# A four-layer transformer block on one core: a score bias folded into the key matrix, and the experts' gated product moved to VectorE

### What does this kernel compute?

```python
def _layernorm(x, axis=-1, eps=1e-05):
    m = jnp.mean(x, axis=axis, keepdims=True)
    v = jnp.var(x, axis=axis, keepdims=True)
    return (x - m) / jnp.sqrt(v + eps)

# layer 0, cross attention: 16 heads of 64, 64 context rows, q = layernorm(x)
q_h = (q @ Wq.T + bq).reshape(bz, len_q, N_HEADS, D_K).transpose(0, 2, 1, 3)
k_h = (k @ Wk.T + bk).reshape(bz, len_k, N_HEADS, D_K).transpose(0, 2, 1, 3)
scores = jnp.einsum('bhqd,bhkd->bhqk', q_h, k_h) / jnp.sqrt(jnp.float32(D_K))
scores = jnp.where(att_mask[:, None, None, :], jnp.float32(-1000000000.0), scores)
attn = jax.nn.softmax(scores, axis=-1)
...
# layer 3, feed-forward: 8 experts of width 352, the best 2 weighted by w_te
g = jnp.einsum('th,eih->tei', x, gate_w)
u = jnp.einsum('th,eih->tei', x, up_w)
h = jax.nn.silu(g) * u
y = jnp.einsum('tei,ehi,te->th', h, down_w, w_te)
```

### What was edited?

Two things are rebuilt, and all four orders are new.

The layer norm of layer 0 makes rows whose mean is zero, so the last feature is minus the sum of the others. The last column of each query weight row is subtracted from the other 127 (GpSimd, at the start), the normed tile keeps 127 features, and its 128th is set to 1. The freed column of the query weights takes bq, and the mask is added to the last row of M0 by a one-row product when M0 is made. The separate bias, its split, its transposes and its two products a score tile go.

The experts' unit: ScalarE's copy of the up half goes, and the product moves from GpSimd to VectorE, which reads the up half from PSUM. The bank is free for the next use after VectorE's product, where before it was after ScalarE's copy.

```diff
 ORDER = {
...
-            pool.memset(prod[:, 2048:2560], 0.0).then_inc(memsets, 1)
+            pool.memset(last_row[0:1, 0:D - 1], 0.0).then_inc(memsets, 1)
+            pool.memset(last_row[0:1, D - 1:D], 1.0).then_inc(memsets, 1)
+            for w in batches:
+                pool.memset(w.XH[:, :, D - 1:D], 1.0).then_inc(memsets, 1)
...
+            wq = part(wa_sb, WA, "Wq").rearrange("p (c d) -> p c d", d=D)
+            pool.wait_ge(ld_wq, 16)
+            pool.tensor_tensor(wq[:, :, 0:D - 1], wq[:, :, 0:D - 1], wq[:, :, D - 1:D].to_broadcast([P, NC8, D - 1]),
+                               ALU.subtract).then_inc(wq_ready, 1)
+            pool.wait_ge(wq_ready, 1)
+            pool.wait_ge(ld_cols, 16)
+            pool.tensor_scalar(wq[:, :, D - 1], part(cols_sb, COLS, "bq0"), 0.0, None, ALU.add).then_inc(wq_ready, 1)
...
-                        m = CHUNKS[u % 3][1]
-                        yield
-                        pool.wait_ge(*act_out.at(n, "silu", 2 * u + 2))
-                        pool.tensor_tensor(w.HT[u % 6][0:m, :], w.HT[u % 6][0:m, :], w.SG[u % 2][0:m, :],
-                                           ALU.mult).then_inc(*pool_out.mark(n, "h"))
+                        continue
...
                     act.activation(w.SG[u % 2][0:m, :], slot_bank(n, "up", u)[0:m, 0:256],
                                    ACT.Silu).then_inc(*act_out.mark(n, "silu"))
-                    if u >= 4 and u % 3 == 1:
-                        act.wait_ge(*pe_side.at(n, "y", u // 3))
-                    copy(w.HT[u % 6][0:m, :], slot_bank(n, "up", u)[0:m, 256:512]).then_inc(*act_out.mark(n, "silu"))
...
-                    count_prep(dve.tensor_copy(hi, v))
-                    settle_prep()
-                    count_prep(dve.tensor_tensor(r1, v, hi, ALU.subtract))
...
-                    dve.tensor_scalar(w.XH[:, s, :], w.X[:, s, :], w.mv[:, s, 0:1], w.rs[:, s:s + 1],
+                    dve.tensor_scalar(w.XH[:, s, 0:d], w.X[:, s, 0:d], w.mv[:, s, 0:1], w.rs[:, s:s + 1],
...
+                        dve.wait_ge(*act_out.at(n, "silu", u + 1))
+                        if u >= 4 and u % 3 == 1:
+                            dve.wait_ge(*pe_side.at(n, "y", u // 3))
+                        dve.tensor_tensor(w.HT[u % 6][0:m, :], w.SG[u % 2][0:m, :], slot_bank(n, "up", u)[0:m, 256:512],
+                                          ALU.mult).then_inc(*dve_out.mark(n, "h"))
...
+                        pe.matmul(bank[:, 0:(B - 1) * P], last_row[0:1, :],
+                                  m0row[0:1, 1:B, :, :].rearrange("p b q k -> p (b q k)"), start=True, stop=False)
                         mm = pe.matmul(bank[:, 0:(B - 1) * P], W["Wq"][:, c * P:(c + 1) * P],
-                                       KVbd[:, c, 1:B, :].rearrange("p b k -> p (b k)"), start=True, stop=True)
+                                       KVbd[:, c, 1:B, :].rearrange("p b k -> p (b k)"), start=False, stop=True)
...
-                elif kind == "b0":
-                    pe.wait_ge(ld_cols, 16)
...
-                    for b in range(1) if c == 0 else range(1, B):
-                        for cc in range(NC8):
-                            mm = pe.matmul(bank[:, b * NC8 + cc:b * NC8 + cc + 1], KVbd[:, cc, b, :],
-                                           part(cols_sb, COLS, "bq0")[:, cc:cc + 1], start=True, stop=True)
...
                     for h in range(2):
-                        pe.matmul(w.banks[h], w.XT[:, s, :], M0[:, n, 4 * h:4 * h + 4, :].rearrange("p c k -> p (c k)"),
-                                  start=True, stop=False)
-                    for h in range(2):
-                        mm = pe.matmul(w.banks[h], ones_bf[32 * n:32 * n + 4, :],
-                                       bias0[32 * n:32 * n + 4, 512 * h:512 * h + 512], start=False, stop=True)
+                        mm = pe.matmul(w.banks[h], w.XT[:, s, :], M0[:, n, 4 * h:4 * h + 4, :].rearrange("p c k -> p (c k)"),
+                                       start=True, stop=True)
...
-                    pe.wait_ge(*act_out.at(n, "silu", 2 * k + 2))
+                    pe.wait_ge(*dve_out.at(n, "h", k + 1))
...
-                    pe.wait_ge(*pool_out.at(n, "h", u + 1))
+                    pe.wait_ge(*dve_out.at(n, "h", u + 1))
```

More of the change, by code:

```diff
@@ L57 @@
 ORDER = {
[L58 to L72, removed]
+    "pool": ("20101P233PP00100P10111302300213320220011300000000102010011122131111120113132221222232201322223230303"
+            "33120333333110030312101023211132232223323333"),
@@ new lines @@
+    "act": ("PPPPPP0PPPP00PPP10100PPPPPPPPPP11P1P0P021P0110033011023003003232221010310300011213320110000210101210"
+            "1223003210022112011302332310132011222201301031233332121200122122021212310302302033201023301233123002"
+            "1300320131300100310030210030210030121010101211310112210002010211011113311021003120111012222123323110"
+            "32223221232221131223323332132223322323322233323233323332333232333333333"),
+    "dve": ("PPPPP3PPPPP0010P110PP3002P02PPPPPPPPPP3P21PP0110010P0PP001PP1P1PP10001PP0110111032333222130303021332"
+            "1323220302102103310022023200121021301311201221103213230012000212200230120312020313211313023011013321"
+            "0131200032020302020103012012031020210121110211310300310110311123311020321131230120232221221231222331"
+            "12322333322323322323233232333332233333333"),
@@ new lines @@
+    "pe": ("PPPPP0PPPPPP0P0PPP3110PPP0PP0PP1PPPPPPPP0P01PP10P00PPP1PP1102P0PP0101P103023011102030210033332201010"
+            "2213000331010212233110310113020122201001302121203021130202312021320232113130212021323201300001032331"
+            "2213102032122010202012311011312203033200201001133203120013123010222320320131030010101320031012001321"
+            "0110020210213333121011312010201120021001121311131202311030231122013212321023123123232322323212211323"
+            "132332332232322332233223233323233233233332333333333"),
@@ L86 @@
            ("xT5", 1), ("gate", 1), ("tanh", 1), ("qf", 1), ("kf", 1), ("unit_exp", 2 * H2), ("oT", 1), ("mixT", 1),
-           ("xT6", 1), ("exp3", 2), ("probsT3", 2), ("valuesT3", 1), ("headsT3", 1), ("xT7", 1), ("r_exp", 2), ("silu", 2 * UNITS)]
+           ("xT6", 1), ("exp3", 2), ("probsT3", 2), ("valuesT3", 1), ("headsT3", 1), ("xT7", 1), ("r_exp", 2), ("silu", UNITS)]
 ACT_SIDE = [("unitsT", 4), ("yw", 2 * E3)]
@@ L94 @@
            ("var5", 2), ("xh5", 2), ("wv", 1), ("unit_max", 4), ("mix", 2), ("x3", 1),
-           ("var6", 2), ("xh6", 2), ("q3", 1), ("shift3", 2), ("heads3", 2), ("x4", 1), ("var7", 2), ("xh7", 2), ("r_neg", 1)]
+           ("var6", 2), ("xh6", 2), ("q3", 1), ("shift3", 2), ("heads3", 2), ("x4", 1), ("var7", 2), ("xh7", 2), ("r_neg", 1),
+           ("h", UNITS)]
 DVE_SIDE = [("wte", 1)]
 POOL_OUT = [("rs0", 2), ("xb0", 1), ("rs1", 2), ("rms1", 4), ("xb1", 1), ("rms2", 4), ("rs2", 2), ("xb2", 1), ("rs3", 2),
-            ("xb3", 1), ("rs4", 2), ("rs5", 2), ("vmix", 16), ("rs6", 2), ("rs7", 2), ("h", UNITS)]
+            ("xb3", 1), ("rs4", 2), ("rs5", 2), ("vmix", 16), ("rs6", 2), ("rs7", 2)]
 def chain(s1, s2, s3, s4, n):
@@ L142, in build @@
         ones_bf = sb("ones_bf", [P, P], BF16)
+        last_row = sb("last_row", [1, P], BF16)
         w1q = sb("w1q", [P, FF], BF16)
@@ L152, in build @@
         M0, VO0 = (MV[:, k, :, :].rearrange("p b (c k) -> p b c k", c=NC8) for k in range(2))
-        bias0 = sb("bias0", [P, NC8 * P], BF16)
         KT = [None, sb("KT1", [P, B, CTX]), sb("KT3", [P, B, CTX])]
@@ L237, in build @@
         spare = slots[1].KF[:, :, :].rearrange("p a b -> p (a b)")
-        bpart = prod[:, 2048:2560].bitcast(BF16).rearrange("p (b c r) -> p b c r", b=B, c=NC8)
-        bres = spare[:, 0:64].rearrange("p (r k) -> p r k", r=2)
         m0w = spare[0:1, 64:128].bitcast(I32)
@@ L319, in build @@
         mrows = sem("mrows")
+        wq_ready = sem("wq_ready")
         prep_mm = sem("prep_mm")
@@ L333, in build @@
         JOBS = ([("K0", c, "ad", c) for c in range(NC8)]
[L334 to L338, removed]
+                + [("M0a", 0, "d", 2), ("M0a", 1, "a", 3)]
+                + [("M0", c, "da"[c % 2], 4 + c % 4) for c in range(NC8)]
                 + [("V0", c, "ad", 4 + c % 4) for c in range(NC8)]
[L340 to L343, removed]
+                + [("VOa", 0, "d", 4), ("VOa", 1, "a", 5)]
+                + [("VO", c, "da"[c % 2], 4 + (c + 2) % 4) for c in range(NC8)]
+                + [("K1", 0, "d", 6), ("V1", 0, "d", 7), ("K3", 0, "d", 4), ("V3", 0, "d", 5), ("Lfc", 0, "d", 6),
+                   ("Lpj", 0, "d", 7)])
         JOB = {(k, c): n for n, (k, c, _, _) in enumerate(JOBS)}
@@ L405, in _ @@
                 pool.memset(v[:, :, :, :], 0.0).then_inc(memsets, 1)
-            pool.wait_ge(memsets, 7)
+            pool.wait_ge(memsets, 11)
+            wq = part(wa_sb, WA, "Wq").rearrange("p (c d) -> p c d", d=D)
[5 more added lines that the diff above has]
```

(53 more changed lines are left out.)

### Where does the old version spend its time?

The page is one execution under the profiler, slowest core; times in us unless marked ns, Lnnn a source line. Parts: engine busy times, 40 slices in busy tenths (PEclk is TensorE's granted clock), DMA queues, the critical chain, the costliest instruction groups (busy, mean ns, idle before and its releaser), DMA issues.

```text
span 478.1 us, 7629 instructions
## 1 busy us (share of the span) xinstructions
PE 418.2 (87%) x2708; PEld 317.1 (66%) x2708; DVE 324.9 (68%) x753; ACT 268.8 (56%) x638; POOL 242.1 (51%) x328
## 2 busy tenths in 40 slices
PE   5999696778797786989698898899999999999996
PEld 5587485334675553666565566677888787888885
DVE  5797888899968989846969877667994544330000
ACT  3317241145454555886732488787464587776664
POOL 5212203220053467798140269998775445566685
PEclk9968979699898999999996999999999999999999
DMA  8800000190000000000000000000000000000000
GB/s 287 298 0 1 1 2 0 30 332 1 1 1 1 1 0 1 1 2 1 0 1 0 1 2 1 1 1 1 1 2 0 1 1 0 24 2 0 1 1 23
DMA packets 7829, 12.30 MB, mean 26 GB/s; under 512 B 640, under 2 KB 6208, under 8 KB 7664
## 3 DMA queue, kind: packets, MB, share of 16 engines
q1 hardware_dynamic: 7696, 11.75, 7.4%
q0 software_dynamic: 96, 0.07, 0.1%
HBM read 11.29 MB, written 0.52 MB: 25 GB/s over the span
## 4 chain that ended last, share of the span: by engine, by line
PE 55%; DVE 22%; POOL 12%; ACT 6%; issue 3%; DMA 1%; POOLq 0%; DVEq 0%; ACTq 0%
PE ps L1581 16%; PE ps L1594 8%; POOL prod L485 5%; PE ps L1399 3%; PE ps L1338 3%; DVE mx L946 3%; POOL prod L490 2%; PE ps L1536 2%; PE ps L1386 2%; PE ps L1236 2%; PE ps L1257 2%; DVE prod L1139 2%; DVE MV L954 2%; DVE st L923 1%; ACT MV L526 1%
## 5 line engine op out<-in xcount | busy, mean ns | idle before, releaser
L1581 PE MATMUL ps<-XT,gu_sb 128*128 128x256 f32 (+1 forms) x384 | 92.1, 383 | 0.8 <-ACT MV L526 0.7
L512 POOL TENSOR_TENSOR MV<-MV 128x256 f32<-128x256 f32 (+1 forms) x96 | 71.7, 762 | 35.9 <-ACT MV L526 35.1
L526 ACT ACTIVATE MV<-ps 128x256 f32<-128x256 f32 (+5 forms) x146 | 71.6, 499 | 29.3 <-PE ps L1243 6.7
L1581 PEld LDWEIGHTS ps<-XT,gu_sb 128*128 128x128 f32 (+1 forms) x384 | 65.5, 181 | 17.5 <-ACT MV L526 3.3
L418 POOL TENSOR_SCALAR ve<-mv 128x2 f32<-128x2 f32 x32 | 7.2, 225 | 120.4 <-DVE mv L926 112.8
L711 ACT ACTIVATE MV<-ps 128x256 f32<-128x256 f32 (+1 forms) x96 | 37.1, 386 | 30.5 <-PE ps L1581 28.6
L1594 PEld LDWEIGHTS ps<-dn_sb,MV 128*128 128x128 f32 (+1 forms) x384 | 46.6, 191 | 2.7 <-POOL MV L512 0.6
L1594 PE MATMUL ps<-dn_sb,MV 128*128 128x128 f32 (+1 forms) x384 | 47.7, 276 | 0.4 <-POOL MV L512 0.4
L485 POOL TENSOR_TENSOR prod<-XG,wv 128x1280 f32<-128x1280 f32 x16 | 38.0, 2372 | 16.0 <-DVE wv L1112 15.3
L946 DVE TENSOR_REDUCE mx<-ps 128x16 f32<-128x1024 f32 x24 | 29.2, 1218 | 13.6 <-PE ps L1615 9.9
L934 DVE TENSOR_SCALAR XH<-xall,mv,rs 128x128 f32<-128x128 f32 x64 | 24.1, 419 | 15.6 <-POOL rs L419 15.5
(11 more groups left out here) (271 smaller groups left out, 929.1 us busy)
## 6 DMA issues: line engine op xcount, KB each, us to landing
gu_sb<-in_gateup SPq DMA_DIRECT2D x1, 2816.0 KB, 9.3
gu_sb<-in_wa SPq DMA_DIRECT2D x3, 512.0 KB, 8.3
dn_sb<-in_down SPq DMA_DIRECT2D x2, 512.0 KB, 11.5
we_sb<-in_we SPq DMA_DIRECT2D x1, 716.0 KB, 12.6
gu_sb<-in_wa SPq DMA_DIRECT2D x1, 640.0 KB, 4.2
wc_sb<-in_wc SPq DMA_DIRECT2D x1, 640.0 KB, 10.5
rows_sb<-in_rows SPq DMA_DIRECT2D x1, 576.0 KB, 7.6
xall<-in_x SPq DMA_DIRECT2D x1, 512.0 KB, 6.4
```

What stands on the lines that cost most here:

```text
L512: pool.tensor_tensor(w.HT[u % 6][0:m, :], w.HT[u % 6][0:m, :], w.SG[u % 2][0:m, :], ALU.mult).then_inc(*pool_out.mark(n, "h"))
L526: return act.activation(out_ap, in_ap, ACT.Copy)
L1581: mm = pe.matmul(slot_bank(n, "up", u)[0:m, 256 * k:256 * k + 256], gu_sb[:, k, e * I3 + i0:e * I3 + i0 + m], batches[n].XT[:, :, :].rearr ...
```

### How long did it take before?

| | |
|---|---|
| Median of two runs | 481.39 us |
| Profiled execution | 480.28 us, span 478.1 us |
| TensorE (PE) busy | 418.2 us, 87% |
| VectorE (DVE) busy | 324.9 us, 68% |
| ScalarE (ACT) busy | 268.8 us, 56% |
| GpSimd (POOL) busy | 242.1 us, 51% |
| Mean granted TensorE clock | 0.954 |
| Chain that ended last, by engine | PE 55%, DVE 22%, POOL 12%, ACT 6% |

### What was predicted before the run?

TensorE and VectorE were taken to share the limit before the experts' work fills TensorE, and TensorE alone after. 481.4 us less 9 (bias) and 2 (shorter unit path) gave 470.4; forecast 470 us, range 461 to 480.

### What happened to the run time?

New time over old: 1.0085, so slower.

The changed kernel takes 482.0 us (median of 22 runs, 480.57 to 486.93) against 479.36 us for the kernel before in the same comparison (21 runs, 474.76 to 482.79). The ratio is 1.0085 with a 95% interval of 1.0059 to 1.0111: slower by about 4 us by the ratio and 2.6 us by the medians, where 11 us less was forecast.

The account below looks back on a forecast made before the run.

Parts of the forecast that it names:

- The bias: 9 us less on the chain: Layer 0's score bias: dropping its products, less the added one-row products, takes about 9 us of chain work off TensorE.
- 7.6 us of bias products: Early block of 48 128x1 bias products on TensorE: holds the chain for 7.62 us, all counted as saved.
- 4.2 us of bias additions: Two bias products ahead of each score tile's end: 0.53 us a tile, 4.2 us for eight tiles, counted as saved.
- The fold's replacement: Ten one-row products added on TensorE, about 0.27 us each, 2.7 us in all.
- The subtraction on the query weights: GpSimd's new subtraction at the start: falls while the keys are still being multiplied, so counted as nothing.
- The product: 40 us on VectorE: Experts' gated units: 96 products of 0.42 us add 40 us to VectorE, nearly all after 300 us, where it has room.
- late feeding of TensorE, near 490 us: Rival, 200 to 280 us: experts' units on VectorE delay softmaxes, ending near 490 us; slower by over 2% given 0.05.
- 2 us for the shorter path from silu to the down product: Experts' units: path shortens by 0.7 us each, mattering only where TensorE still waits; counted as 2 us gained.
- several us either way: The new orders of all engines: can move the end by several us in either direction; no term in the sum.

### Why was the prediction wrong?

The main cause: in the first 160 us VectorE, and the chain of softmax steps through it, sets the pace and not TensorE, so the TensorE work that the fold sheds was worth little, and what the fold puts in its place cost that little again. With the fold alone, in the old orders, the kernel took 482.2 us against 480.6 us before, a ratio of 1.0044 (0.9991 to 1.0098): nothing gained, where 9 of the forecast 11 us were to come from there; and with the bias left out and nothing in its place, 16.4 us less TensorE work gained only 2 to 6 us. The product and the new orders then about cancel each other.

- **The bias: 9 us less on the chain, measured as nothing.** This is the step that failed. The forecast took 7.6 us of bias products, and 4.2 us of bias additions, as time that would go because the chain of waits, followed back from the end, ran through them. But VectorE was working through the same microseconds: the block of bias products ended at 33.0 us, and VectorE had the softmax of the first tile ready for TensorE only at 32.1 us. With the bias left out altogether and nothing in its place, TensorE did 16.4 us less and the kernel took 475.2 us against 480.65, a ratio of 0.9967 (0.9924 to 1.0010). With 9.8 us more work on VectorE early on, the kernel took 492.4 us, 11.8 us more. Whether VectorE's load or the length of the softmax chain counts was not separated, and past 160 us it is neither alone: from 160 to 320 us some 30% of the chain of the kernel before is GpSimd's multiplications and sums of tiles up to 128x1280. The Trainium skill, "Perfetto Trace Analysis", section "Optimization Strategy", says that the most contended engine can change over a kernel's regimes; the trace agrees, with VectorE busy 134.5 and TensorE 130.0 of the first 160 us, and TensorE 153.2 of the last 158.

- **The fold's replacement, counted as nothing but 2.7 us of one-row products.** It cost some 4 to 7 us (482.2 us with the fold, 475.2 with no bias at all, both in the old orders; ratios to the kernel before 1.0044 and 0.9967). The trace shows where it begins: the products for the key matrix wait for the mask row, which VectorE writes, and start at 13.1 to 13.6 us instead of 9.9; TensorE's granted clock from 14 to 20 us is then 0.50 to 0.74 in the three runs with the fold in the old orders, instead of 1.00, and the first score tile's maximum begins at 24.1 to 25.4 us instead of 20.2 (17.5 us with no bias at all). The subtraction on the query weights, counted as nothing, was done at 10.1 us and did not come last. The one-row products, with what they slow, cost about 4 us of TensorE's time and not 2.7. How the 4 to 7 us divide among these was not separated.

- **The product: 40 us on VectorE, nearly all where it has room.** The size was right (37.7 us, of it 35.7 us after 320 us), the conclusion wrong. Mean room is no room for a step that must come at once: in this kernel each engine runs its steps in one fixed order. With the product alone moved, in the old orders, the kernel took 493.8 us, 13 us more than before; the first long stall is a third product that waits behind a reduction and, on VectorE too, the small steps of the router, which weighs the experts, and TensorE's down products start at 324.4 us instead of 316.7. The forecast had named late feeding of TensorE, near 490 us, but the other way round (softmaxes waiting behind the products, from 200 to 280 us), and gave a slowdown of over 2% one chance in twenty.

- **2 us for the shorter path from silu to the down product.** In the new orders a gain is there, and larger: the kernel took 482.0 us with the product on VectorE and 489.7 us with it on GpSimd (ratios to the kernel before 1.0085 and 1.0177), and TensorE's waits for the product after 320 us are 1.5 instead of 6.7 us.

- **The new orders, "several us either way".** Both edits in the old orders took 499.3 us, in the new ones 482.0 us. The sum is then: fold 0 to 2 us, product 13 us, a few us more for both together, new orders some 17 us back, in all a few us slower. Taken in another order the same runs say: fold 0 to 2 us, new orders 7 us more with the product still on GpSimd (482.2 to 489.7 us), product 8 us back. The terms depend on one another, as these two sums show, and where I put the products in VectorE's old order is one choice among many; how much a better place would cost was not tried.

### What carries over to other kernels?

A step on the chain of waits is worth its time only if nothing else runs beside it that ends as late: before counting it, look at which engine is fuller in that stretch, and ask what the next step of the engine that gets shorter work would then wait for. A product that moves to an engine with idle time on average still stands in that engine's queue; look for what is ahead of it at the moment it is due. Where the order of steps is fixed by hand, price an edit with its orders, and the orders by a run with the edit in the old ones.

### What did the runs show of the hardware?

Some VectorE operations stretch beside GpSimd. In the router's weights, with the product alone moved, a comparison of 128x14 with both inputs in SBUF took 1.25 us, and the same step 0.18 us in the kernel before. It ended at 321.36 us, as a GpSimd addition of two SBUF inputs ended at 321.33; the next long one, 0.70 us, ended at 322.21 us, another GpSimd addition at 322.17. The GpSimd rows of that stretch:

```profile
320.05 1.28 POOL L491 TENSOR_TENSOR prod<-prod 128x512 f32<-128x512 f32 x1
321.40 0.77 POOL L494 TENSOR_TENSOR prod<-prod 128x256 f32<-128x256 f32 x1
```

The Trainium skill, "SBUF — State Buffer", section "SBUF: two separate sides", says that a VectorE operation with two SBUF inputs and a GpSimd operation that reads SBUF take one port pair in turn, each for its whole length. These times agree with it. In the changed kernel two operations of a layer norm, 0.34 us each in the median, together took 3.66 us beside two GpSimd operations (in the second block of rows), and ended at 341.69 us as the second of those ended at 341.61. TensorE waited 1.7 us for them:

```profile
338.03 3.66 DVE L910 TENSOR_SCALAR XH<-xall,mv,rs 128x128 f32<-128x128 f32 x2
```

```profile
337.84 2.43 POOL L492 TENSOR_TENSOR prod<-XG,wv 128x1280 f32<-128x1280 f32 x1
340.35 1.26 POOL L497 TENSOR_TENSOR prod<-prod 128x512 f32<-128x512 f32 x1
```

The clock fell along with the losses. TensorE's mean granted clock from 160 to 320 us was 0.97 before, 0.93 in the changed kernel and 0.91 with VectorE's added work. In the run with the product moved, TensorE stood idle for 7.4 us until 324.36 us, and the stretch from 320 to 340 us then had a clock of 0.83. Over the 26 runs of the kernel before beside the experiments the mean clock of a run lay between 0.943 and 0.971 and the time between 483.41 and 474.95 us, about 3 us less for each 0.01 more; the changed kernel had 0.930 to 0.941 in every run, 0.9375 on average where those 26 had 0.954. By these numbers, as an estimate, the lower clock is worth some 5 us, no less than the whole slowdown; no run separates it from the idle time that goes with it.
